# Attention maxima subtracted by an fp32 matmul on four row tiles, in place of an fp32r matmul over a rounded half and its remainder

**Profile.** One profiled execution on the slowest core, in us unless ns is written; L12 is line 12 of the kernel. 1 busy time (PEld: TensorE's weight loads), 2 busy tenths in 40 slices (PEclk: granted clock), 3 DMA queues, 4 the chain that ended last, 5 costly groups with the idle time before them and its releaser, 6 DMA issues.

```text
span 967.4 us, 20474 instructions
## 1 busy us (share of the span) xinstructions
PE 911.7 (94%) x7054; PEld 805.9 (83%) x7055; DVE 596.1 (62%) x1437; ACT 522.2 (54%) x1057; POOL 339.8 (35%) x318
## 2 busy tenths in 40 slices
PE   5799986899998989999999999999999999999996
PEld 5679984466565668888889899999999999999996
DVE  5988566667755676666656467556464656565453
ACT  3584312655544644555644466565575757565552
POOL 3549202211211155555555143324343332432222
PEclk9999998999999989999999999999999999999999
DMA  8300002000002011111124652524334342523222
GB/s 252 93 1 1 2 1 93 1 2 2 1 1 70 27 47 69 63 63 63 63 74 162 204 131 46 143 45 126 51 65 115 78 100 38 141 39 51 45 45 33
DMA packets 48943, 64.01 MB, mean 66 GB/s; under 512 B 9984, under 2 KB 41920, under 8 KB 48768
## 3 DMA queue, kind: packets, MB, share of 16 engines
q0 software_dynamic: 17504, 34.87, 15.6%
q1 hardware_dynamic: 31248, 27.46, 9.7%
q10 hardware_dynamic: 144, 1.05, 0.4%
HBM read 38.59 MB, written 24.77 MB: 66 GB/s over the span
## 4 chain that ended last, share of the span: by engine, by line
PE 73%; DVE 7%; ACT 3%; issue 1%; DMA 0%; POOL 0%; SPq 0%; DVEq 0%; POOLq 0%; ACTq 0%
PE PS L135 21%; PE PS L136 20%; PE PS L137 20%; PE PS L797 3%; DVE mxpad L1048 2%; PE PS L1710 2%; PE PS L838 2%; PE PS L824 2%; PE PS L844 1%; ACT recs L953 1%; ACT prT L934 1%; PE PS L1260 1%; DVE mxT L1059 1%; DVE hidl L141 0%; PE PS L805 0%
## 5 line engine op out<-in xcount | busy, mean ns | idle before, releaser
L1756 ACT ACTIVATE hideh<-PS,be 128x256 fp32r<-128x256 f32 x280 | 140.6, 502 | 152.2 <-PE PS L137 152.2
L1784 POOL DMA_INDIRECT out_rows<-y,toki x70 | 123.9, 1770 | 265.0 <-DVE y L1824 255.0
L141 DVE TENSOR_TENSOR hidel<-act32e,hideh 128x256 fp32r<-128x256 f32 x280 | 118.5, 425 | 107.8 <-ACT act32e L1758 107.3
L135 PE MATMUL PS<-xTeh,wfch 128*128 128x256 f32 x560 | 159.4, 285 | 2.1 <-issue 1.1
L136 PE MATMUL PS<-xTel,wfch 128*128 128x256 f32 x560 | 158.5, 283 | 0.0
L137 PE MATMUL PS<-xTeh,wfcl 128*128 128x256 f32 x560 | 158.4, 283 | 0.0
L135 PE MATMUL PS<-wprh,hideh 128*128 128x256 f32 x560 | 157.9, 282 | 0.0
L137 PE MATMUL PS<-wprh,hidel 128*128 128x256 f32 x560 | 154.8, 277 | 0.0
L136 PE MATMUL PS<-wprl,hideh 128*128 128x256 f32 x560 | 154.8, 277 | 0.0
L1758 ACT ACTIVATE act32e<-PS,be 128x256 f32<-128x256 f32 x280 | 140.9, 503 | 2.8 <-DVE hidel L141 2.8
L135 PEld LDWEIGHTS PS<-xTeh,wfch 128*128 128x128 f32 x560 | 107.3, 192 | 3.7 <-issue 2.6
(11 more groups left out here) (272 smaller groups left out, 2119.1 us busy)
## 6 DMA issues: line engine op xcount, KB each, us to landing
xr<-routed_rows SPq DMA_DIRECT2D x36, 272.0 KB, 2.8
fcraw<-in_Wfc POOLq DMA_DIRECT2D x8, 1024.0 KB, 5.8
prraw<-in_Wproj POOLq DMA_DIRECT2D x8, 1024.0 KB, 8.4
X<-in_x SPq DMA_DIRECT2D x8, 512.0 KB, 6.5
out_rows<-X SPq DMA_DIRECT2D x8, 512.0 KB, 2.9
routed_rows<-pads SPq DMA_DIRECT2D x8, 272.0 KB, 4.4
out_rows<-y,toki POOLq DMA_INDIRECT x70, 3.8
ctx<-in_ctxT SPq DMA_DIRECT2D x4, 256.0 KB, 6.6
```

Of the source, the lines that this page charges most:

```text
L135: nc.tensor.matmul(out, wh, xh, start=first, stop=False)
L141: return eng.tensor_tensor(out, whole, high.bitcast(F32), ALU.subtract)
L1756: nc.scalar.activation(hid[0][:, j, :], PS[:, j % 4, 0:BLK], ACT.Gelu_apprx_tanh, bias=bias)
L1784: nc.gpsimd.indirect_dma_start(out=out, out_offset=bass.IndirectOffsetOnAxis(ap=toki[:, h:h + 1], axis=0), in_=y[:, h, :], in_offset=None, ...
```

**Timings so far.**

| | before |
|---|---|
| time, median of 3 runs | 964.97 us (964.14 to 967.13) |
| the profiled execution: time, span | 969.2 us, 967.4 us |
| TensorE matmuls (PE) busy | 911.7 us, 94% |
| TensorE weight loads (PEld) busy | 805.9 us, 83% |
| VectorE (DVE) busy | 596.1 us, 62% |
| ScalarE (ACT) busy | 522.2 us, 54% |
| GpSimd (POOL) busy | 339.8 us, 35% |
| mean granted TensorE clock | 0.987 |

**Computes.**

```python
def _L0_xattn_ref(queries, keys, values, Wq, bq, Wk, bk, Wv, bv, Wo, bo):
    H, dk = 16, 16
    q = (queries @ Wq + bq).reshape(B, L, H, dk)          # L = 512
    k = (keys @ Wk + bk).reshape(B, S, H, dk)             # S = 64
    v = (values @ Wv + bv).reshape(B, S, H, dk)
    scores = jnp.einsum('blhd,bshd->bhls', q, k)
    causal = jnp.triu(jnp.ones((L, S), dtype=bool), k=1)
    scores = jnp.where(causal[None, None], -jnp.inf, scores)
    attn = jax.nn.softmax(scores / sqrt(dk), axis=-1)
    out = jnp.einsum('bhls,bshd->blhd', attn, v).reshape(B, L, H * dk)
    return out @ Wo + bo
```

**Patch.** The doubling of the maxima on VectorE goes, and so does the split. ScalarE writes the transposed maxima to `mxT` in fp32, and `mx_ready` comes from there. `sel` and `mxT` are fp32 instead of fp32r, so the matmul in `key_scores`, whose text is unchanged, is now in fp32; `sel` has minus one in four rows of each 32 instead of eight, and its rounding copy on VectorE goes too. The addresses of the other tiles stay.

```diff
             mxpad = tmp("mxpad", [P, TB, P])
-            mxh = tmp("mxh", [P, L], F32R)
-            mxT = tmp("mxT", [P, L], F32R)
-            selraw = tmp("selraw", [P, KD, P])
-            sel = tmp("sel", [P, KD, P], F32R)
+            tmp.at += 4 * L
+            mxT = tmp("mxT", [P, L])
+            sel = tmp("sel", [P, KD, P])
+            tmp.at += 4 * KD * P
...
             def attention_sync(sp):
-                sp.dma_start(selraw[:].rearrange("p m n -> p (m n)"), d["sel"]).then_inc(t_in, 16)
+                sp.dma_start(sel[:].rearrange("p m n -> p (m n)"), d["sel"]).then_inc(t_in, 16)
...
                 def transpose_maxima(b):
-                    pe.wait_ge(mx_twice, b + 1)
+                    pe.wait_ge(n_max, TB * b + TB)
...
-                def maxima_high(b):
+                def evac_maxima(b):
                     act.wait_ge(mxT_psum, b + 1)
-                    nc.scalar.activation(mxh[:], PS[:, MB, :], ACT.Copy).then_inc(mx_high, 1)
+                    nc.scalar.activation(mxT[:], PS[:, MB, :], ACT.Copy).then_inc(mx_ready, 1)
...
-                def maxima_twice(b):
-                    dve.wait_ge(n_max, TB * b + TB)
-                    pad = mxpad[:].rearrange("p t (j c) -> p (t j) c", j=NG)
-                    nc.vector.tensor_copy(pad[:, :, 4:8], pad[:, :, 0:4]).then_inc(mx_twice, 1)
-
-                def maxima_split(b):
-                    dve.wait_ge(mx_high, b + 1)
-                    nc.vector.scalar_tensor_tensor(mxT[:], mxh[:].bitcast(F32), lowrow, PS[:, MB, :],
-                                                   ALU.mult, ALU.add).then_inc(mx_ready, 1)
...
                 dve.wait_ge(t_in, 32)
-                nc.vector.tensor_copy(sel[:], selraw[:])
                 nc.vector.tensor_copy(causalT16[:], causalT[:]).then_inc(consts_ready, 1)
...
                     maxima(b + 1, 3)
-                    maxima_twice(b + 1)
                     invert_sums(b)
                     if b + 3 < B:
                         for t in range(TB):
                             apply_part(b + 3, t)
-                    maxima_split(b + 1)
                     divide(b)
...
-    small[:, 20] = np.where(np.arange(P) % 32 // 4, -1.0, 0.0)
     sel = np.zeros((P, 2, 2, S), np.float32)
     for r in range(P):
-        if r % 32 < 8:
+        if r % 32 < 4:
             sel[r, r % 4 // 2, r % 2] = -1.0
```

More of the change, by code:

```diff
@@ L740, in attention_stage @@
             hTp = [hTp_at("hTb" + n, [P, KD, L], F32R) for n in "hl"]
-            lowrow = small[:, 20:21]
-            (hn_var, hn_rstd, hn_ready, hT_psum, hT_ready, q_psum, qT_ready, bo_added, n_psum, n_max, mx_twice,
-             mxT_psum, mx_high, mx_ready, s_psum, p_ready, o_psum, o_divided, oT_high, oT_ready, y_psum, x2_ready,
+            (hn_var, hn_rstd, hn_ready, hT_psum, hT_ready, q_psum, qT_ready, bo_added, n_psum, n_max,
+             mxT_psum, mx_ready, s_psum, p_ready, o_psum, o_divided, oT_high, oT_ready, y_psum, x2_ready,
              s_chain, ws_in, ws_high, ws_low, hT_high, w_high, w_split, t_in, consts_ready,
@@ L746, in attention_stage @@
                 ctx, """b_hn_var b_hn_rstd b_hn_ready b_hT_psum b_hT_ready b_q_psum b_qT_ready b_bo_added b_n_psum
-                b_n_max b_mx_twice b_mxT_psum b_mx_high b_mx_ready b_s_psum b_p_ready b_o_psum b_o_divided
+                b_n_max b_mxT_psum b_mx_ready b_s_psum b_p_ready b_o_psum b_o_divided
                 b_oT_high b_oT_ready b_y_psum b_x2_ready b_chain b_ws_in b_ws_high b_ws_low b_hT_high b_w_high
@@ L970, in attention_scalar @@
                     x_high(1, i)
-                maxima_high(0)
+                evac_maxima(0)
                 for m in range(KD):
@@ L993, in attention_scalar @@
                         evac_q(b + 2, 0)
-                    maxima_high(b + 1)
+                    evac_maxima(b + 1)
                     if after:
@@ L1105, in attention_vector @@
                 maxima(0, 3)
-                maxima_twice(0)
                 x_low(1, 1)
                 stats_part(2)
-                maxima_split(0)
                 for t in range(TB):
```

**Effect.** Run time went up by 0.59%.

The changed kernel took 973.43 us (median of 8 runs, 970.26 to 974.94). The kernel before, in the 8 runs compared with it, took 967.19 us. The ratio is 1.0059, with a 95% interval of 1.0038 to 1.0080, so by the ratio the change costs 5.7 us (3.7 to 7.7); the two medians lie 6.2 us apart. The profiled execution of the changed kernel took 974.94 us, its span 973.1 us, against 967.4 us before. The line of the score products is 823 now, that of the subtraction 827.

The account below looks back on a forecast made before the run. The prediction took TensorE to set the pace in the attention, busy 19.25 of 20 us. The fp32 subtractions add 11.8 us and ended stops return 4.6 us: +7.2 us on 964.97 us gives 972.2 us, range 968.5 to 976.5.

Parts of the forecast that it names:

- The fp32 form costs 11.8 us: Attention: 16 subtractions of the maxima in fp32 cost 10.1 to 13.4 us more of TensorE's order, taken as 11.8 us.
- Nothing hides it: Attention: the longer subtractions lie on TensorE between products without a gap, so all 11.8 us should show.
- TensorE gets back only the stops for VectorE, not the full length of the two steps: Attention: dropping doubling and split, 0.95 us a batch, returns only TensorE's stops for VectorE, 4.6 us in all.
- 0.75 us comes off the stop of 1.8 us before the last batch's products, and 0.75 us off the 1.6 us stop for the division: Attention: two single TensorE stops, for split and division, each shrink by 0.75 us, beside 3.1 us from six batches.
- The stages behind are bound by TensorE too, so the delay reaches the end: Stages after attention: also bound by TensorE, so the +7.2 us should reach the end.
- The strongest way to a time that isn't slower: Attention: fp32 adds only 0.33 us each, about 5.3 us; steps return 7.6 us; near 962.7 us; chance of faster 0.03.

**Why the prediction was right, and where its steps missed.**

The prediction was 972.2 us, 7.2 us more than the 964.97 us that it started from; measured were 973.43 us against 967.19 us, 5.7 us more (3.7 to 7.7). The direction and the size hold. That the absolute time came nearer than the difference is luck: the runs of the kernel before were about 2 us higher in the comparison than in the three runs that the prediction started from.

**The main cause: the subtraction of the maxima in fp32 takes 0.86 us of TensorE's order where it took 0.23 us in fp32r, 16 times, on an engine that is busy 19.25 of 20 us.** With the fp32 matmul alone, and the VectorE steps kept, the kernel was 8.4 us slower (5.3 to 11.4), and a batch 1.25 us longer, which is twice 0.63 us. In the traces of the attention, with two short stretches at a lower clock taken out, the fp32 form adds 9.2 us and the two VectorE steps that go (the doubling of the maxima and the split into a rounded half and its remainder) give back 4.4 us; the change as a whole adds 4.9 us there (172.1 to 177.0 us).

**"The fp32 form costs 11.8 us."** Mis-sized: it is 16 x 0.63 = 10.1 us in order time, of which 9.2 us show in the attention. The prediction had two rows for the price, 1.07 us for the score products of the same shape and 0.86 us for half of a product with the values, and took the middle. The measured price is that of the lower row, though its tiles have another form (128 rows by 32 columns) than those of the subtraction (32 by 128). The 1.07 us belong to a group that follows other work; right behind it, the second group of the same form took 0.86 us, and the products with the values stand behind another fp32 group too. Why the first one costs more wasn't tried.

**"Nothing hides it."** True for most, not for one of the 16. In the last batch the longer subtraction took up time in which TensorE had waited for the normalized rows. This row is from the waits of TensorE in the kernel before:

```profile
PE PS L1260 <- DVE hn L127: 0.6, 1, 0.6
```

The kernel with the fp32r subtraction and no VectorE steps has the same 0.6 us wait; the three traces with fp32 don't. In the first batch another 0.17 us fell into a wait for VectorE's maxima (1.14 us before, 0.97 us with fp32). This is why the fp32 form added 9.2 us to the attention with the VectorE steps, and 9.3 us without them, and not 10.1 us.

**"TensorE gets back only the stops for VectorE, not the full length of the two steps."** Right: with the steps gone and the matmul still in fp32r, a batch was 0.61 us shorter, not 0.95 us, and the kernel 3.5 us faster (1.7 to 5.3), where the full 0.95 us in 8 batches would be 7.6 us. The forecast was 4.6 us, and the attention became 4.4 us shorter, but not by the terms of the forecast. The output projection's wait for `mxT` (3.1 us in six batches) went, as forecast. Each batch gained a little more than its stop of about 0.5 us, and the last one 1.0 us: from one group of score products to the next it took 321.30 - 301.73 = 19.57 us before and 315.58 - 297.02 = 18.56 us without the steps. There TensorE also waited less before it transposes the maxima, 0.77 us where it was 0.99 us with the doubling. Together these six gave 4.1 us. That this made up for what the two single stops, in the next step, didn't give is luck.

**"0.75 us comes off the stop of 1.8 us before the last batch's products, and 0.75 us off the 1.6 us stop for the division."** This step failed. The two are one stop, in the second batch, counted twice: once on the weight loads and once on the matmuls. The timeline of the kernel before has them side by side:

```profile
189.48 0.34 PEld L824 LDWEIGHTS PS<-qT,kbd 32*128 32x128 f32 x8 [1.82 <-issue]
189.51 0.71 PE L824 MATMUL PS<-qT,kbd 32*128 32x512 f32 x4 [1.62 <-DVE oT L1071]
```

And that stop only went from 1.6 to 1.5 us; about 0.15 us came off, where 1.5 us were given back. The division stands behind the split in VectorE's order, but it also waits for the transposes of the inverted sums. In the kernel before these end at 187.90 us, and the division starts 0.25 us later, behind the split:

```profile
186.86 1.04 PE L858 MATMUL PS<-ident,recs 128*128 128x128 f32 x8
...
187.49 0.75 DVE L1059 SCALAR_TENSOR_TENSOR mxT<-mxh,small,PS 128x512 fp32r<-128x512 f32 x1 [1.08 <-ACT mxh L938]
188.15 1.21 DVE L1071 TENSOR_TENSOR oT<-oT,PS 128x1024 f32<-128x1024 f32 x1
```

With the split gone it waits for the transposes. The chain of the kernel with the fp32r subtraction and without the VectorE steps has their end, 187.75 us, and the division 0.09 us behind it:

```profile
186.86 0.89 PE PS L857 x8
...
187.84 1.23 DVE oT L1060
```

Taking the split off VectorE's order moved the division only to its next condition.

**"The stages behind are bound by TensorE too, so the delay reaches the end."** It held in sum: +4.9 us in the attention by the traces, 5.7 us in the whole (3.7 to 7.7). From the start of the attention's last product to the end of the span, less one wait for a DMA at the beginning of the routed experts, the five traces of the four kernels take 637.3 to 639.7 us. But a single pair of traces would have told another story: of the 5.7 us between the spans of the first profiled executions (967.4 and 973.1 us), 3.3 us are that wait (4.2 us against 0.9 us), which was 0.4 us in a second trace of the same changed kernel and 3.9 us in the kernel with the fp32r subtraction and without the VectorE steps, which was faster than the one before. So it differs between executions of one kernel. What sets it wasn't tried, and how much it added to the medians stays open; the 4.9 us of the attention alone lie within the measured interval.

The strongest way to a time that isn't slower was that the fp32 matmuls overlap so well that they add only 0.33 us each, the difference between the busy times of an fp32 and an fp32r group, while the full 0.95 us come off in each batch. Both halves were refuted: 0.63 us each, and 0.61 us of 0.95 us per batch. The busy time of a group that overlaps its neighbours (0.81 us busy, 0.23 us in the chain) didn't give its price.

**What to carry to other kernels.**

Before work is moved from VectorE to a matmul, price the matmul by its part of TensorE's order in the chain of waits, taken from a group of the same type and number of columns that stands behind a group of its own kind, as the new matmul will: here fp32 took 0.86 us and fp32r 0.23 us for the same four row tiles. Count as gain only the time in which the full engine stopped for the steps that go, count a stop once, though the weight loads and the matmuls both show it, and follow it to the condition that comes next. Where single profiles differ by several us in a stage that the change doesn't touch, take a second trace before that is put to its account, and look at the granted clock of each stretch before two stretches are compared.

**What the hardware showed beyond what was expected.**

Four fp32r matmuls with 512 columns on four row tiles took 0.23 us of TensorE's order together, as one on the whole array did. The Trainium skill says on the page "TensorEngine Tiling (Array Packing)", section "Tiling Modes", that different tiles can run weight loads and matmuls in parallel; the 0.23 us agree. In fp32 the four tiles took 0.86 us behind another fp32 group and 1.07 to 1.14 us in the group before it; the prediction had seen both figures and taken the middle, without a reason for the difference.
